# Cross-attention and an FP4 feed-forward layer: biases, scores and bounds computed in other places

## What was changed

- The tokens lie in DRAM as two contiguous halves. The biases of keys and queries come as eight rows and are turned on TensorE; those of values and output come as three rows (of a tile of 65), are split into three parts in bf16, and are added by one more product with a row of ones in front of the value and the output products. The four additions of the output bias on GpSimd go.
- The values are placed into their chunks by 12 small DMAs, in place of the 24 products with a shifted identity and five copies on ScalarE.
- The bounds are one operation on VectorE, in place of two on ScalarE; they and the reciprocals take one column more (65 or 33), laid out as 5 rows of 13 or 3 of 11.
- The multiplication by the scale that VectorE did for seven units is GpSimd's for all.
- 72 products of the identity, in nine groups of 8, stand between the first products.
- The scores of a tile are 16 products over 32 rows each, four heads at once on four quarters of the rows, each into its own bank (a fourth bank is taken from the fills), and their maxima are 4 reductions per tile in place of 3.
- The order of the loads and of every engine's calls is another.

```diff
-KEY_STEPS = HG
+KEY_STEPS = 1
...
-PER_BANK = 6
+PER_BANK = HEADS // 4
...
+KEEP = 8
+BIAS_ROWS = 65
...
-SCALED_BY_DVE = {("w", 2), ("w", 5), ("w", 8), ("w", 11), ("w", 14), ("h", 1), ("h", 3)}
...
+ODD_ROWS = {65: 5, 33: 3}
...
-def block_bounds(nc, act, u, n, floor):
-    nth_bound = u.nth("bound", n)
-    act.wait_ge(u.amax_done, u.nth("maxima", n))
-    nc.scalar.activation(u.rec[n], u.amax[n], ACT.Relu, bias=floor[:, 0:1], scale=SIXTH_UP).then_inc(u.div_done, 1)
-    act.wait_ge(u.div_done, 2 * nth_bound - 1)
-    nc.scalar.activation(u.rec[n], u.rec[n], ACT.Identity, bias=floor[:, 1:2], scale=1.0).then_inc(u.div_done, 1)
+def block_inverses(nc, dve, u, n):
+    nth_inverse, columns = u.nth("inverse", n), u.amax[n].shape[1] + 1
+    rows = ODD_ROWS[columns]
+    between = u.bounds[:, 0:rows, 0:columns // rows]
+    dve.wait_ge(u.amax_done, u.nth("maxima", n))
+    need(dve, u.rec_done, nth_inverse - 1)
+    nc.vector.tensor_scalar(between, u.amax_odd[n], SIXTH_UP, FLOOR, ALU.mult, ALU.max).then_inc(u.div_done, 1)
+    dve.wait_ge(u.div_done, nth_inverse)
+    nc.vector.reciprocal(u.rec_odd[n].rearrange("p (r c) -> p r c", r=rows), between).then_inc(u.rec_done, 1)
 def block_factors(nc, act, u, n):
     nth_factor = u.nth("factors", n)
-    act.wait_ge(u.amax_done, u.nth("maxima", n))
-    act.wait_ge(u.div_done, 2 * u.nth("bound", n))
+    act.wait_ge(u.rec_done, u.nth("inverse", n))
     nc.scalar.activation(u.amax[n], u.amax[n], ACT.Relu, bias=u.gain[1], scale=u.gain[0]).then_inc(u.factored, 1)
...
-def block_inverses(nc, dve, u, n):
-    dve.wait_ge(u.div_done, 2 * u.nth("bound", n))
-    nc.vector.reciprocal(u.rec[n], u.rec[n]).then_inc(u.rec_done, 1)
...
-def times_scale_from(nc, dve, u, n, sq):
-    dve.wait_ge(u.rounded, u.nth("rounded", n))
-    nc.vector.tensor_tensor(blocks(u.values[n]), blocks(sq), per_block(u.amax[n]), ALU.mult) \
-        .then_inc(u.scaled_dve, 1)
...
-        kbd = sb("kbd", [P, GROUPS, GW])
+        kT = sb("kT", [P, GROUPS, CTX])
...
-        bk, bq = sb("bk", [P, GROUPS]), sb("bq", [P, GROUPS])
-        bo = sb("bo", [P, D])
+        b_rows, bk = sb("b_rows", [2 * GROUPS, P]), sb("bk", [P, GROUPS])
+        bias = sb("bias", [BIAS_ROWS, 2 * D])
+        bias_parts, ones = sb("bias_parts", [BIAS_ROWS, 2 * D], BF16), sb("ones", [BIAS_ROWS, P], BF16)
...
-            def load_bv():
-                sp.dma_start(bv, b_v.partition_broadcast(CTX)).then_inc(ld_bv, 16)
-            def load_bo():
-                sp.dma_start(bo[:, :], b_o.partition_broadcast(P)).then_inc(ld_bo, 16)
+            def load_bias():
+                sp.wait_ge(bias_zero, 1)
+                sp.dma_start(bias[0:BIAS_ROWS:32, 0:D], b_v.partition_broadcast(3)).then_inc(ld_bv, 16)
+                sp.dma_start(bias[0:BIAS_ROWS:32, D:2 * D], b_o.partition_broadcast(3)).then_inc(ld_bo, 16)
+            def place_v(n):
+                sp.wait_ge(v_copied, 1)
+                sp.wait_ge(chunk_zero, len(CHUNKS))
+                by_half = vaug.rearrange("p (n h) d -> p n h d", n=2)
+                at, w = CHUNKS[n]
+                for s, h in enumerate(CHUNK_HEADS[n]):
+                    first, end = max(at, h * CTX), min(at + w, (h + 1) * CTX)
+                    sp.dma_start(v_chunk[n][first - at:end - at, :, s, :],
+                                 by_half[first - h * CTX:end - h * CTX, :, h, :]).then_inc(v_placed, 16)
...
+            load_u(1)
+            load_bias()
+            load_ctx()
+            load_x(1)
             load_u(0)
-            load_x(1)
-            load_u(1)
-            load_ctx()
+            load_u(3)
+            load_u(2)
             load_x(0)
             load_wk()
-            load_u(2)
-            load_u(3)
-            load_bo()
+            load_u(10)
+            load_u(7)
+            load_wv()
             load_wq()
-            load_bv()
             load_u(4)
+            load_u(5)
+            place_v(2)
             load_u(9)
-            load_wv()
+            load_u(6)
+            place_v(1)
             load_u(8)
-            load_u(10)
-            load_u(5)
-            load_u(6)
-            load_u(7)
-            w_turn(0)
             load_wo()
             w_turn(1)
+            place_v(3)
+            place_v(4)
+            place_v(0)
...
-            def add_bias(e):
-                pool.wait_ge(ld_bo, 16)
-                pool.wait_ge(xn_ready, nth("x_layernorm", e))
-                nc.gpsimd.tensor_tensor(x_res[:, e, :], x_res[:, e, :], bo[:, :], ALU.add).then_inc(xb_ready, 1)
...
+            def turn_biases():
+                pe.wait_ge(ld_b, 32)
+                nc.tensor.transpose(sc[:, 1, 0:2 * GROUPS], b_rows[:, :], ident[0:2 * GROUPS, 0:2 * GROUPS]) \
+                    .then_inc(b_turned, 1)
             def product_v():
+                pe.wait_ge(bq_ready, 2)
                 pe.wait_ge(ld_ctx, 16)
                 pe.wait_ge(ld_wv, 16)
+                pe.wait_ge(bias_step, 5)
+                pe.wait_ge(ones_ready, 4)
+                nc.tensor.matmul(v_ps, ones[:, 0:CTX], bias_parts[:, 0:D], start=True, stop=False)
                 for c in range(KC):
-                    last = nc.tensor.matmul(v_ps, ctxT[:, c, :], wv[:, c, :], start=(c == 0), stop=(c == KC - 1))
+                    last = nc.tensor.matmul(v_ps, ctxT[:, c, :], wv[:, c, :], start=False, stop=(c == KC - 1))
                 last.then_inc(v_done, 1)
-            def spread_v():
-                pe.wait_ge(shift_ready, 2)
-                pe.wait_ge(v_copied, 1)
-                pe.wait_ge(k_copied, KEY_STEPS)
-                by_half = vaug.rearrange("p (n h) d -> p n h d", n=2)
-                width = 2 * (DH + 1)
-                for n, (at, w) in enumerate(CHUNKS):
-                    for s, h in enumerate(CHUNK_HEADS[n]):
-                        col = P - (h * CTX - at)
-                        last = nc.tensor.matmul(spread_at[n][0:w, s * width:(s + 1) * width], shift[:, col:col + w],
-                                                by_half[:, :, h, :], start=True, stop=True)
-                    last.then_inc(spread_done, 1)
-            def scores(e, bank):
+            def scores(e):
                 if e == 0:
                     pe.wait_ge(k_copied, KEY_STEPS)
-                    if bank < 2:
-                        pe.wait_ge(spread_copied, (3, len(CHUNKS))[bank])
+                    pe.wait_ge(v_copied, 1)
                 else:
-                    pe.wait_ge(exp_done, nth("exps", e - 1, bank))
+                    for bank in range(SBANKS):
+                        wait_exps(pe, e - 1, bank)
                 wait_copied(pe, ("q", e))
-                for g, first, heads in SCORE_PARTS[bank]:
-                    at, own = (first % PER_BANK) * CTX, (first - g * HG) * CTX
-                    last = nc.tensor.matmul(sc[:, bank, at:at + heads * CTX], qT[:, g, e * P:(e + 1) * P],
-                                            kbd[:, g, own:own + heads * CTX], start=True, stop=True)
-                last.then_inc(s_done, 1)
+                next_bank(("s", e))
+                for g in range(GROUPS):
+                    for bank in range(SBANKS + 1):
+                        rows = slice(bank * DH, (bank + 1) * DH)
+                        last = nc.tensor.matmul(scores_bank(e, bank)[:, g * CTX:(g + 1) * CTX],
+                                                qT[rows, g, e * P:(e + 1) * P], kT[rows, g, :], start=True, stop=True)
+                        if g == GROUPS - 1:
+                            last.then_inc(s_done if bank < SBANKS else turned, 1)
...
+                nc.tensor.matmul(bank_of(("o", e))[:, :], ones[:, :], bias_parts[:, D:2 * D], start=True, stop=False)
                 for c in range(KC):
                     last = nc.tensor.matmul(bank_of(("o", e))[:, :], aT[:, e % 2, c, :], wo[:, c, :],
-                                            start=(c == 0), stop=(c == KC - 1))
+                                            start=False, stop=(c == KC - 1))
...
+            def keep(n):
+                pe.wait_ge(ident_ready, IDENT_STEPS)
+                for _ in range(KEEP):
+                    nc.tensor.matmul(sc[:, 2, 512 - P:], ident[:, :], ident[:, :], start=True, stop=True)
...
             warm()
+            keep(0)
+            keep(1)
+            turn_biases()
+            keep(2)
+            keep(3)
+            keep(4)
+            keep(5)
+            keep(6)
+            turn_largest(0)
+            keep(7)
+            product_k()
+            turn_x(1)
+            turn_x(0)
+            spread_largest(0)
+            keep(8)
+            product_v()
             turn_x(2)
...
-                for h in range(HG):
-                    rows = slice(h * DH, (h + 1) * DH)
-                    nc.vector.tensor_tensor(kbd[rows, :, h * CTX:(h + 1) * CTX],
-                                            k_ps[rows, :].rearrange("p (g s) -> p g s", g=GROUPS),
```

(325 more changed lines are left out.)

669 lines of the change are left out of this document (239 added, 430 removed), and 47 rows, old and new, of tables (FILL_ORDER, HALF_ORDER, SILU_ORDER, SQUARE_ORDER).

## What the kernel has to compute

```python
# layer norm of x, cross-attention to a context of 77 tokens (16 heads of 32), residual
qh, kh, vh = split(ln(x) @ w_q.T + b_q), split(ctx @ w_k.T + b_k), split(ctx @ w_v.T + b_v)
attn = softmax(qh @ kh.T / sqrt(32))
x = x + merge(attn @ vh) @ w_o.T + b_o
# layer norm, gated feed-forward layer of width 1408, residual
def fp4_linear(x, w): return fp4(x) @ fp4(w).T
# fp4: in blocks of 16, scale = max(max|x| / 6, 1e-12), and x / scale rounded to 0, .5, 1, 1.5, 2, 3, 4, 6
y = ln(x)
x = x + fp4_linear(silu(fp4_linear(y, w_gate)) * fp4_linear(y, w_up), w_down)
```

## Where the time went without the edit

| | |
|---|---|
| time, median of 3 runs | 192.26 us (191.54 to 192.29) |
| the profiled execution: its time / the span of its slowest core | 192.34 us / 190.3 us |
| spans of the 8 cores | 185.9 to 190.3 us |
| TensorE, matmul busy | 165.8 us (87%) |
| VectorE busy | 146.2 us (77%) |
| GpSimd busy | 141.5 us (74%) |
| ScalarE busy | 120.1 us (63%) |
| DMA | 54582 packets, 28.28 MB |

### One profiled run, no edit

How to read it: one execution, slowest core, us unless ns; L and a number is a source line. 1 busy time by engine, 2 the same in 40 slices (tenths; PEclk the granted TensorE clock), 3 DMA queues, 4 the chain that set the end, 5 groups by cost and what they waited for, 6 DMA issues and landing times. The chain is left out here.

```text
span 190.3 us, 2811 instructions; the slowest of 8 cores (185.9 to 190.3 us)
## 1 busy us (share of the span) xinstructions
PE 165.8 (87%) x873; PEld 102.6 (54%) x873; DVE 146.2 (77%) x230; ACT 120.1 (63%) x280; POOL 141.5 (74%) x98
## 2 busy tenths in 40 slices
PE   6307999999778999988996999999999889999890
PEld 6306999689656766774452443445445444443340
DVE  0378989999797999989997989949989897450022
ACT  0445735494999999998588675686776766630000
POOL 6055444999979997989897695999999989935000
PEclk9975559999999999999999999999999999999998
DMA  5999999846984199052869495034763399356606
GB/s 115 254 248 335 305 260 270 294 163 117 239 176 85 25 114 209 15 110 59 164 166 220 104 292 102 5 77 87 146 131 64 63 185 180 62 102 50 127 0 222
DMA packets 54582, 28.28 MB, mean 149 GB/s; under 512 B 50779, under 2 KB 50907, under 8 KB 54056
## 3 DMA queue, kind: packets, MB, share of 16 engines
q1 hardware_dynamic: 54280, 28.11, 65.2%
q10 hardware_dynamic: 288, 0.00, 0.1%
HBM read 14.48 MB, written 1.05 MB: 82 GB/s over the span
## 5 line engine op out<-in xcount | busy, mean ns | idle before, releaser
L906 PE MATMUL tp<-gu,xT 128*128 128x512 f16 (+1 forms) x288 | 58.3, 361 | 3.3 <-DMA gu<-half 1.8
L481 POOL TENSOR_TENSOR half<-w_raw,half 128x1024 f16<-128x1024 f32 (+1 forms) x23 | 47.0, 2049 | 5.3 <-ACT half L477 5.3
L906 PEld LDWEIGHTS tp<-gu,xT 128*128 128x128 f16 x288 | 27.5, 98 | 33.6 <-issue 3.0
L266 POOL TENSOR_TENSOR w_raw<-w_raw,w_rec 128x1024 f32<-128x1024 f32 (+1 forms) x17 | 31.9, 1881 | 9.8 <-DVE w_rec L261 9.6
L277 DVE SCALAR_TENSOR_TENSOR w_raw<-sq,w_raw 128x1024 f32<-128x1024 f32 (+1 forms) x23 | 26.8, 1166 | 7.7 <-ACT sq L272 7.7
L477 ACT ACTIVATE half<-w_raw 128x1024 f16<-128x1024 f32 (+1 forms) x23 | 24.0, 1048 | 11.9 <-POOL w_raw L289 4.5
L272 ACT ACTIVATE sq<-w_raw 128x1024 f32<-128x1024 f32 (+1 forms) x23 | 23.4, 1017 | 9.1 <-POOL w_raw L266 3.5
L236 DVE TENSOR_REDUCE w_amax<-w_raw 128x64 f32<-128x1024 f32 (+1 forms) x17 | 20.0, 1180 | 8.1 <-DMA w_raw<-in_ffn_w 8.1
L289 POOL TENSOR_TENSOR w_raw<-w_raw,w_amax 128x1024 f32<-128x1024 f32 (+1 forms) x12 | 22.3, 1860 | 3.3 <-ACT w_amax L1159 2.4
L921 PE MATMUL sc<-dnT,gu 128*128 128x512 f16 x99 | 22.7, 379 | 1.5 <-DMA gu<-half 0.8
L283 DVE SCALAR_TENSOR_TENSOR w_raw<-sq,w_raw 128x1024 f32<-128x1024 f32 (+1 forms) x16 | 18.4, 1152 | 0.2
(11 more groups left out here) (109 smaller groups left out, 272.8 us busy)
## 6 DMA issues: line engine op xcount, KB each, us to landing
w_raw<-in_ffn_w SPq DMA_DIRECT2D x16, 512.0 KB, 13.3
x_res<-in_x SPq DMA_DIRECT2D x2, 512.0 KB, 8.8
dnT<-in_wkT SPq DMA_DIRECT2D x1, 1024.0 KB, 12.1
gu<-in_wqT SPq DMA_DIRECT2D x1, 1024.0 KB, 16.7
dnT<-in_wvT SPq DMA_DIRECT2D x1, 1024.0 KB, 23.8
wo<-in_woT SPq DMA_DIRECT2D x1, 1024.0 KB, 8.9
out<-x_res SPq DMA_DIRECT2D x4, 256.0 KB, 2.3
gu<-half SPq DMA_TRANSPOSE x17, 4.6
```

Of the source, the lines that this page charges most:

```text
L266: nc.gpsimd.tensor_tensor(blocks(u.values[n]), blocks(u.values[n]), per_block(u.rec[n]), ALU.mult) \
L481: engine.tensor_tensor(halves_of(kind, n, 1), whole_of(kind, n), halves_of(kind, n, 0), ALU.subtract) \
L906: last = nc.tensor.matmul(bank_of(name)[:, 0:width], yT[:, a, c, t * P:(t + 1) * P], gu[:, units_[0]:units_[-1] + 1, :, w, c * P:(c + 1) * P],
```

## Timing with the edit

New time over old: 1.063, so slower.

The changed kernel takes 204.5 us (median; 202.7 to 205.6 in the runs that the ratio uses) against 192.3 us, a ratio of 1.063 with a 95% interval of 1.057 to 1.069. In some executions of either kernel the cores of one die show a lower clock and take longer; such executions are left out of the ratios, and where too few were left for an interval the single times are given, but the rows "no idle products" and "that, and the first scores early" of the table come from such executions.

The account below looks back on a forecast made before the run. No single engine bounds it: TensorE and DMAs are full in the attention, TensorE and GpSimd in the feed-forward stage. 192.3 - 7 (front) + 2 (GpSimd) = 187.3 us, between 181.0 and 192.5.

Parts of the forecast that it names:

- the front gains 7 us: Ahead of the first gate product: fuller clock, no spreading products, shorter scores and bounds off ScalarE together save some 7 us.
- The full clock from 20 to 30 us: TensorE in the attention: products ahead keep it busy, so full clock saves up to 4.3 us, counted as 2.5.
- the discount: Front: queries wait for weights loaded behind four weight units and the value weights, cutting the clock gain to 2.5 us.
- The 24 spreading products: TensorE in the attention: the products that spread the values were 2.7 us and go.
- the scores fall from 10.7 to about 5 us: Attention scores, 40 products before: four heads at once bring them to about 5 us, perhaps half on the path.
- The copies of the values by DMA cost nothing: Placing the values by small DMAs in the attention: the prediction gave this no term.
- GpSimd's added work costs 2 us at the end: Seven more multiplications, 13.0 us, less four additions: net 8 us on GpSimd, of which 2 us count at the end.
- the strongest way to the other side: GpSimd sets the end: no idle time, last transposes 5 us later against 3 gained, 194 us; chance of slower 0.17.

Follow-up runs that it names:

- no idle products: The changed kernel without its 72 idle products on TensorE; 205.1 us (one time), beside 204.3 with them.
- that, and the first scores early: Changed kernel, front reordered on every engine, value product in a fills bank behind the first tile's scores, VectorE's first-score steps earlier; profiled execution 217.0 us.

## Afterwards

### Why the prediction was wrong

The forecast was 187.3 us; 204.5 us were measured. The main cause is the order of the front. TensorE takes its products from one list, and the changed list has the value product ahead of the queries and the keys behind idle products. So the first scores started at 43.4 us in place of 34.3 on the median core, and the way from there to the end kept its length (153.2 us before, 153.8 after). On the slowest cores the 9.3 us by which the queries started late come in two parts: the product of the keys ended 4.6 us later (29.0 in place of 24.4 us), and the stretch from there to the queries, which now holds the value product, its bias and eight idle products, grew from 2.4 to 7.1 us. TensorE waited for nothing in it; the query weights landed some 5 us later than before (28.5 to 30.2 us on the eight cores, 21.1 to 25.5 before), but still more than 5 us ahead of the queries. Put alone into the old kernel, the late order is enough for almost half of the loss: with the query weights loaded behind the value weights and the value product ahead of the queries that kernel became 3.0% slower (2.1 to 3.8). A second cause sits on top: small copies of the values, ahead of weight loads on one DMA queue, held that queue 26.1 us; with the copies moved behind the loads (and one transpose with them) the changed kernel took about 199.8 us in place of 204.3.

- *Step: the front gains 7 us.* It lost 9.8: the first gate product came at 102.2 us in place of 92.4. This is the step that failed; its parts follow:
- *The full clock from 20 to 30 us is worth 4.3 us, 2.5 after a discount because the queries wait for their weights.* The durations did fall as forecast: keys and queries took 3.7 and 7.3 us in place of 7.1 and 8.3, 4.4 us less. But the idle products that raised the clock held the keys until 25.3 us. With all 72 taken out, the keys started at 19.5 us at the low clock and took 7.1 us, the queries started at 35.4 us beside 36.0, and the time was the same (205.1 us). Idle products alone, in the old kernel, gave a ratio of 0.995 (0.989 to 1.002): they saved 3.3 us in the product of the keys, and 2.1 us of it went back when TensorE next had to wait and the clock fell to 0.53. And the discount named the wrong wait: in the changed kernel TensorE never waited for the query weights. I saw that the order had changed and priced it only against the clock; the start of the queries had to be worked out as a time (it went from 26.4 to 36.0 us), and there TensorE's own list set it, not the load.
- *The 24 spreading products, 2.7 us, go, and the scores fall from 10.7 to about 5 us.* The sizes were right: all scores together were 5.4 us, those of the first tile 1.1 us (43.46 to 44.59). The gain behind them was smaller and did not show: from the first scores to the first gate product it took 58.1 us before and 58.8 after, but 56.2 with the copies of the values moved behind the loads. So some 2 us were gained there and eaten by those copies. Whether the new join (scores of a whole tile that need all four banks free) eats more of it was not isolated.
- *The copies of the values by DMA cost nothing.* I did not price them at all. On the slowest core VectorE then waited 4.2 us for weight units, TensorE 4.9 us behind it, and the clock fell to 0.71 from 50 to 60 us.
- *GpSimd's added work costs 2 us at the end.* Its busy time rose by 11.5 us, not 8, as new constants were added too, and it cost nothing there: from the first gate product to the end 95.1 us before and 94.9 after. With six multiplications given back to VectorE the kernel became 3 us slower still (207.5 us). So the strongest way to the other side that I named (GpSimd sets the end, 194 us) had the right sign, but the wrong engine and stretch, and less than a sixth of the loss.

What stays open: that the late queries are the cause inside the changed kernel too was argued from the timelines and not shown by taking them away. Three attempts started something earlier there, and each moved the wait. Query weights and queries moved forward on the DMA queue and on TensorE alone left VectorE standing 11.4 us for the value product (ratio 1.103). The same with the lists of ScalarE and VectorE changed too left the first scores waiting for the bank that held the value product (1.047). The value product moved behind the first scores brought these to 35.9 us, but left VectorE standing 6.2 us for the values, and the first gate product came at 110.4 us. What they show is that the value product cannot be late either: its copy feeds the queue and VectorE's list. In the second of them the queries started at 28.7 us with TensorE waiting 1.0 us for the transposed tokens, so even there they were 2 us later than before: ScalarE began the first normalized tile at 24.8 us in place of 12.6 (slowest cores), and why was not isolated. If the parts add up, which no run tests, the loss is 3% for the late order, 2% for the copies and some 1% that has no run of its own.

### What to carry to other kernels

When a change reorders loads and lists, work out the start of each first product (weights landed, list reached, bank free) before pricing any duration; a shorter product behind a later start is worth nothing. Put no DMA that waits for a computed value ahead of loads on the same queue. And where every engine's order is a fixed list, a step moved on some lists and not on the others can cost more than it gains: half a move turned one late product into 11.4 us of standing on VectorE (ratio 1.103). The same move on all lists cost less (1.047), but did not beat leaving the order as it was (1.042).

### What the runs showed of the hardware

- With 30 idle products in the old kernel the granted clock was 1.00 from 15 to 20 us, with a wait of 1.0 us in it; behind a further wait of 1.8 us it was 0.78 from 20 to 25 us and 0.53 from 25 to 30. Neither adding them there (0.995, 0.989 to 1.002) nor taking all 72 out of the changed kernel (205.1 beside 204.3 us, few runs) changed the time beyond its noise.
- Products over 32 rows on four quarters do run side by side: four of them start every 0.11 us (43.60, 43.71 and 43.83 us), where the product of the keys, over all 128 rows and as wide (77 columns), starts one every 0.115 us (32 in 3.69 us); the clock was 1.00 for both. The Trainium skill, "TensorE: Matmul & The Clock Gate", section "Part 3: Packing small matmuls", says that products in different row groups overlap; the trace agrees.
- In these traces VectorE took no later step while one waited, 11.4 us at the longest (front reordered on the queue and TensorE alone). The Trainium skill says of it ("Perfetto Trace Analysis", section "Tensor Engine Instruction (MATMUL, LD_WEIGHTS)") that ScalarE, VectorE and GpSimd are strict first-in, first-out; for VectorE this case agrees.
- Two engines can hold each other up inside an operation, where no wait is listed. VectorE's subtraction over 1x1024 took 2.0 to 2.1 us in the changed kernel, the one over 33x1024, with GpSimd idle, 1.22 us. On each of the eight cores the long one began while GpSimd ran a multiplication over 128x1024 and ended 1.07 to 1.09 us behind the end of that; GpSimd's next operation (128x2) then took 1.70 us, where the same one later took 0.70. A step over 128x1024 on VectorE at 25.6 us, beside another such multiplication, kept its 1.16 us. Which operations collide was not isolated.
